# Self products of a graph network: three fp32r products in place of one full fp32 product

**Profile.** The page is one execution under the profiler, slowest core; times in us unless marked ns, Lnnn a source line. Parts: engine busy times, 40 slices in busy tenths (PEclk is TensorE's granted clock), DMA queues, the critical chain, the costliest instruction groups (busy, mean ns, idle before and its releaser), DMA issues.

```text
span 2529.6 us, 33484 instructions
## 1 busy us (share of the span) xinstructions
PE 2048.4 (81%) x10777; PEld 1569.8 (62%) x10777; DVE 1455.7 (58%) x3206; ACT 1146.9 (45%) x2655; POOL 975.2 (39%) x868
## 2 busy tenths in 40 slices
PE   3431266988988978999999997999899899989880
PEld 2421265887888866444444564688688688777760
DVE  8988656887987984777777366222212221364113
ACT  4300242444444443777777443465366456431330
POOL 2002767777777677777100005100000000027556
PEclk9655678999999986999999998999999999979995
DMA  8950052122122142677767143143244234302334
GB/s 316 339 161 1 9 182 60 25 81 64 30 76 64 36 130 79 171 188 196 193 186 185 47 124 90 55 116 108 69 125 119 76 95 128 107 28 75 116 104 117
DMA packets 296210, 282.59 MB, mean 112 GB/s; under 512 B 137552, under 2 KB 272851, under 8 KB 295311
## 3 DMA queue, kind: packets, MB, share of 16 engines
q1 hardware_dynamic: 263093, 266.16, 35.8%
q0 software_dynamic: 31744, 10.55, 2.2%
q10 hardware_dynamic: 1242, 4.25, 0.6%
HBM read 188.27 MB, written 101.43 MB: 115 GB/s over the span
## 4 chain that ended last, share of the span: by engine, by line
PE 54%; DVE 4%; POOL 3%; issue 2%; ACT 2%; DMA 2%; POOLq 0%; ACTq 0%; SPq 0%; DVEq 0%
PE bank L1315 18%; PE bank L1179 7%; PE bank L1172 7%; PE bank L1301 3%; PE bank L1342 3%; PE bank L1227 2%; PE bank L1478 2%; PE bank L1233 2%; POOL xs_d L944 2%; PE bank L1110 2%; PE bank L1488 2%; PE bank L1229 1%; POOL yg L964 1%; PE bank L1273 1%; DVE am L2331 1%
## 5 line engine op out<-in xcount | busy, mean ns | idle before, releaser
L879 POOL DMA_INDIRECT cells<-val,idx x672 | 742.6, 1105 | 441.4 <-DVEq L2240 202.4
L2331 DVE SCALAR_TENSOR_TENSOR am<-row,below_s,RA 128x500 fp32r<-128x500 f32 (+1 forms) x700 | 436.2, 676 | 52.6 <-PE bank L1110 52.1
L1110 PE MATMUL bank<-V,am 128*125 128x260 f32 x2500 | 387.1, 295 | 71.1 <-DVE am L2331 70.1
L1812 ACT ACTIVATE turn<-piece 128x458 fp32r<-128x458 f16 x525 | 306.8, 587 | 217.9 <-PE bank L1315 193.5
L1315 PE MATMUL bank<-turn,Z_hi 125*128 125x458 f32 x1050 | 397.5, 379 | 5.7 <-issue 5.7
L1110 PEld LDWEIGHTS bank<-V,am 128*125 128x125 f32 x2500 | 331.3, 189 | 106.9 <-DVE am L2331 101.2
L1315 PE MATMUL bank<-turn,Z_lo 125*128 125x458 f32 x1050 | 392.5, 374 | 0.0
L1724 ACT ACTIVATE side<-row,plus_s 128x500 f16<-128x500 f32 (+1 forms) x448 | 257.9, 656 | 5.8 <-DVE am L2528 5.7
L927 POOL TENSOR_TENSOR XT_lo<-xT_s,XT_hi 128x250 fp32r<-128x250 f32 x5 | 3.6, 721 | 628.8 <-ACT xT_s L1842 628.8
L2696 DVE TENSOR_TENSOR scaled<-bank,RD 128x458 f32<-128x458 f32 x42 | 24.7, 630 | 353.2 <-PE bank L1315 353.2
L1097 PE MATMUL bank<-V,a 128*125 128x260 f32 x1250 | 198.3, 293 | 31.4 <-ACT a L1627 27.6
(11 more groups left out here) (505 smaller groups left out, 2871.9 us busy)
## 6 DMA issues: line engine op xcount, KB each, us to landing
piece<-cells_t SPq DMA_DIRECT2D x105, 572.5 KB, 3.8
cells<-VR SPq DMA_DIRECT2D x25, 896.0 KB, 16.8
cells<-zeros SPq DMA_DIRECT2D x25, 896.0 KB, 30.8
cells_t<-strip SPq DMA_DIRECT2D x50, 400.0 KB, 4.8
RA<-cells SPq DMA_DIRECT2D x30, 625.0 KB
ring<-cells SPq DMA_DIRECT2D x30, 625.0 KB
cells<-val,idx POOLq DMA_INDIRECT x672
y_d<-ystage SPq DMA_DIRECT2D x38, 224.0 KB
```

Of the source, the lines that this page charges most:

```text
L879: pool.indirect_dma_start(out=cells, out_offset=bass.IndirectOffsetOnAxis(ap=at, axis=0), in_=number, in_offset=None).then_inc(done, 16)
L1110: last = mm(bank[4 + d][0:P, 0:260], am[:, k % NY, d * P:(d + 1) * P], V[:, s, m % HEADS, :], start=i == 0, stop=i == T - 1)
L1812: fn(turn32[:, t % KQ, :], piece[t // KQ][:, t % KQ, :], ACT.Copy).then_inc(t32_rdy, 1)
L2331: stt(am[:, y % NY, 0:n], row1[:, m % 3, 0:n], below_s[:, s, h:h + 1], slot_of(c, s)[:, 0:n], ALU.is_ge, ALU.mult).then_inc(am_rdy, 1)
```

**Starting point.**

| what | value |
|---|---|
| time, median of 3 runs (lowest to highest) | 2537.44 us (2534.03 to 2540.6) |
| the profiled execution's own time | 2531.35 us |
| span of the profiled execution | 2529.6 us |
| mean granted TensorE clock | 0.902 |
| busy: TensorE, VectorE, ScalarE, GpSimd | 81%, 58%, 45%, 39% of the span |
| stretch of the 21 chunks and of the Z stages of the second and third layer | 1640 to 2202 us |
| TensorE busy in that stretch of 562 us | 542.15 us, granted clock 0.98 |

**Computes.**

```python
h = x @ W_in + b_in
for l in range(3):
    agg = segment_sum(h[src], dst) / deg
    h = relu(agg @ W_agg[l] + h @ W_self[l] + b_hid[l])
return h @ W_out + b_out
```

**Modification.** The weights of the self product and the chunk's columns of XT are each split into an fp32r high part (ScalarE copies it) and an fp32r low part (VectorE subtracts the high part). The self product becomes hi x hi + lo x hi + hi x lo: twelve fp32r products per chunk. The weights are split once per layer, the columns once per chunk. Four new buffers lie in room that was free in this stage.

```diff
@@ TensorE
                 pe.wait_ge(z_ev, l * T + (T + 2))
-                pe.wait_ge(ld_wself, l * 16 + 16)
+                pe.wait_ge(w_rdy, l + 1)
...
                     pe.wait_ge(gn_sum, q + 1)
+                    pe.wait_ge(own_rdy, q + 1)
+                    parts = ((Wself_hi, own_hi), (Wself_lo, own_hi), (Wself_hi, own_lo))
                     for f in range(2):
-                        for k in range(2):
-                            last = mm(bank[6 + f][:, 0:CW], Wself[:, k, f * 128:(f + 1) * 128], XT[:, k, bass.ds(g * CW, CW)], start=k == 0, stop=k == 1)
+                        for i, (w, own) in enumerate(parts):
+                            for k in range(2):
+                                last = mm(bank[6 + f][:, 0:CW], w[:, k, f * 128:(f + 1) * 128], own[:, k, :], start=i == 0 and k == 0, stop=i == 2 and k == 1)
                     last.then_inc(gn_mm, 1)
@@ ScalarE
+            def own_high(q, own):
+
+                act.wait_ge(gn_mm, q + 1)
+                fn(own_hi[:, :, :], own, ACT.Copy).then_inc(own_hi_rdy, 1)
+
             with act.Fori(0, 3) as l:
                 for t in range(KQ):
                     widen(l * NG, t)
+                act.wait_ge(gn_mm, l * NG + 1)
+                act.wait_ge(ld_wself, l * 16 + 16)
+                fn(Wself_hi[:, :, :], Wself, ACT.Copy).then_inc(w_hi_rdy, 1)
                 for t in range(T):
                     act.wait_ge(z_mm, l * T + (t + 1))
                     fn(Z_hi[:, t, :], bank[t % 2][0:P, 0:D], ACT.Copy).then_inc(z_hi, 1)
                 with act.Fori(0, NG - 1) as g:
                     for t in range(KQ, T):
                         widen(l * NG + g, t)
+                        if t == 2 * KQ:
+                            own_high(l * NG + g, XT[:, :, bass.ds(g * CW, CW)])
                     for t in range(KQ):
                         widen(l * NG + g + 1, t)
                 for t in range(KQ, T):
                     widen(l * NG + (NG - 1), t)
+                    if t == 2 * KQ:
+                        own_high(l * NG + (NG - 1), XT[:, :, (NG - 1) * CW:NG * CW])
@@ VectorE
                     tt(Z_lo[:, t, :], bank[t % 2][0:P, 0:D], Z_hi[:, t, :].bitcast(FP32), ALU.subtract).then_inc(z_ev, 1)
+                dve.wait_ge(w_hi_rdy, l + 1)
+                tt(Wself_lo[:, :, :], Wself, Wself_hi[:, :, :].bitcast(FP32), ALU.subtract).then_inc(w_rdy, 1)
                 with step.loop(NG, 7) as g:
...
                     dve.tensor_copy(over[:, 2, :], over_rest[:, :]).then_inc(over_ev, 1)
+                    dve.wait_ge(own_hi_rdy, q + 1)
+                    tt(own_lo[:, :, :], XT[:, :, cols], own_hi[:, :, :].bitcast(FP32), ALU.subtract).then_inc(own_rdy, 1)
                     dve.wait_ge(ag_mm, q + 2)
```

More of the change, by code:

```diff
@@ L191, in build_model @@
         Wself = below(2 * D).rearrange("p (k n) -> p k n", k=2)
-        VR, (V,), (_, FW, ring2, hid, ystage, V2, V2a, tab2, onehot2, onehot2f, virt2, virt2s), (_, _, ybuf_a, _, _, _, ybuf_b, _, diagt), (XT, *piece, turn32, Z_lo, Wagg, over_j, over_i, over, over_rest), (xn_all, _, FWA, W1_hi, W1_lo, b2_1, gates1_T), (_, _, yg) = shared(
+        VR, (V,), (_, FW, ring2, hid, ystage, V2, V2a, tab2, onehot2, onehot2f, virt2, virt2s), (_, _, ybuf_a, _, _, _, ybuf_b, _, diagt), (XT, *piece, turn32, Z_lo, Wagg, over_j, over_i, over, over_rest, own_hi, own_lo), (xn_all, _, FWA, W1_hi, W1_lo, b2_1, gates1_T), (_, _, yg) = shared(
             "VR", T * 1040,
@@ L202, in build_model @@
             + [("turn32", [128, KQ, CW], F32R), ("Z_lo", [P, T, D], F32R), ("Wagg", [128, 3, 2, D], FP32), ("over_j", [128, T, 32], F32R),
-               ("over_i", [32, CW], BF16), ("over", [32, 3, D], BF16), ("over_rest", [32, D], FP32)],
+               ("over_i", [32, CW], BF16), ("over", [32, 3, D], BF16), ("over_rest", [32, D], FP32),
+               ("own_hi", [128, 2, CW], F32R), ("own_lo", [128, 2, CW], F32R)],
             [("xn_all", [P, T, D], FP32), ("xn_rest", [128, 2 * CC - T * D], FP32), ("FWA", [128, 8, WS], FP32), ("W1_hi", [128, 8 * 2 * D], F32R),
@@ L213, in build_model @@
             [("XT_hi", [128, 2, 640], F32R), ("XT_lo", [128, 2, 640], F32R), ("hh1_all", [128, 4 * J * P], FP32), ("xsl", [128, XRING, D], FP32)])
-        SC, (_, onehot1), (row1, Eh, EA, O, XC), (row2, R0, R1), (RD, scaled), (wring, _, ysl), (_, xn_s, xT_s) = shared(
+        SC, (_, onehot1), (row1, Eh, EA, O, XC), (row2, R0, R1), (RD, scaled, Wself_hi, Wself_lo), (wring, _, ysl), (_, xn_s, xT_s) = shared(
             "SC", 5980,
@@ L219, in build_model @@
             [("row2", [128, 2, HEADS, 500], FP32), ("R0", [128, 500], FP32), ("R1", [64, 500], FP32)],
-            [("RD", [128, CC], FP32), ("scaled", [128, 2, CW], FP32)],
+            [("RD", [128, CC], FP32), ("scaled", [128, 2, CW], FP32), ("Wself_hi", [128, 2, D], F32R), ("Wself_lo", [128, 2, D], F32R)],
             [("wring", [128, WRING, WS], FP32), ("SC_gap", [128, 4050 - WRING * WS], FP32), ("ysl", [128, YRING, D], FP32)],
@@ L399, in build_model @@
         landed2 = sem("landed2")
+        own_hi_rdy = sem("own_hi_rdy")
+        own_rdy = sem("own_rdy")
+        w_hi_rdy = sem("w_hi_rdy")
+        w_rdy = sem("w_rdy")
         strip_in = [sem(f"strip_in{k}") for k in range(2)]
```

**After the run.** Change in run time: -0.27%.

The changed kernel takes 2527.84 us (median of 10 runs, 2523.39 to 2535.17), the kernel before 2534.23 us (median of 10, 2531.17 to 2540.6). The ratio is 0.9973, interval 0.9960 to 0.9986: 6.8 us less, between 3.5 and 10.1.

What follows compares the result with a forecast made beforehand. TensorE was taken to set the pace in the three graph-network layers. Gains of 12.0 us over 21 chunks less 3.9 us of layer costs gave -8.1 us, 2529.3 us, taken as 2529.5, 8 times in 10 between 2522 and 2537.

Steps and rivals of the forecast that it cites:

- each new product costs the 0.209 us of an aggregation product: Self product on TensorE: twelve fp32r products at 0.209 us take 2.51 us instead of 3.08, removing 0.57 us per chunk.
- the splits of a chunk's columns are off the path: Per chunk, ScalarE's high part (1.2 us) and VectorE's low part fall into idle time, done long before the aggregation ends.
- the split of the weights costs 1.3 us a layer on the path: Z stage: high part ahead of first Z_hi (0.62 us), low part behind last Z_lo (0.69 us); 3.9 us in all.
- late weight load: At a layer's start, the weights might load late; allowed for in the range, with no size of its own.
- kept group boundary: Between groups, a boundary might keep 0.2 us of each gain; allowed for in the range.
- The outcome that was given the largest chance: Whole kernel: faster by over 0.3%, chance 0.50, against 0.42 for within 0.3% and 0.08 for slower.
- The strongest case for a slower kernel: Self product: twelve products run unoverlapped at 0.379 us, 4.5 us a chunk, giving 2571 us; slower at all had chance 0.08.

**Why the prediction was right, and where its terms were off.**

The main cause of the outcome is the chunk: twelve fp32r products take 2.51 us where four full fp32 products took 3.08, and with the aggregation between them a chunk takes 23.41 us instead of 24.01. Over 21 chunks that is 12.6 us. Two runs show that these products set the time. With all the splits kept and the old products put back, the kernel took 2539.87 us where the changed one, run beside it, took 2530.72; by their ratios to the kernel before they are 12.4 us apart (9.2 by the medians). With four more fp32r products in each chunk it took 2544.14 us, 17.0 us above the changed kernel by the ratios (13.4 by the medians).

- The step that each new product costs the 0.209 us of an aggregation product held: 2.51 us for twelve, 3.36 us for sixteen. The gain was forecast at 0.57 us a chunk and is 0.60, because the 100 aggregation products also went from 20.93 to 20.90 us. The Trainium skill ("FP8 and Floating Point Precision", section "TensorE Precision Notes") says that a true fp32 product makes four passes through the array. The trace does not count passes, but it fits: a full product took 0.770 us here, 3.7 times an fp32r product. By that page, and with one pass for an fp32r product, three terms would save a quarter of 3.08 us, an estimate of 0.77 us a chunk. The 0.57 us saved are less, as 0.209 us for each of twelve is more than 0.193 us, a sixteenth of the 3.08.
- The step that the splits of a chunk's columns are off the path held: with all splits kept and the old products put back, a chunk took 24.01 us again. ScalarE's copy was sized at 1.2 us and took 0.952. VectorE's subtraction took 1.113 us, out of idle time. The Trainium skill ("VectorE: DVE Perf Modes", the section on the TRN2 errata) gives (N + 151)/0.96 ns for an fp32 tensor_tensor add, an estimate of 1.111 us for 916 elements and 0.691 us for the 512 of the weights. The trace agrees for this subtraction, with 1.113 and 0.682.
- The step that the split of the weights costs 1.3 us a layer on the path, 3.9 us in all, had the direction right and the size too high. The operations took what was expected, 0.612 and 0.682 us. But the first adds 0.52 us to the chain, as it overlaps the end of the widening ahead of it, and the second 0.53 us, as it starts before the last Z_lo has ended (from there to the aggregation 1.98 us instead of 1.45). That is about 1.0 us in the second and in the third layer, and 3.1 us if the first were like them. In the first layer no such loss shows: from the last chunk of the input product to the first aggregation the changed kernel took 30.2 us and the kernel before 30.4, but over the first 10 us of Z products there the granted clock was 1.00 in the changed kernel and 0.83 before. With the splits kept and the old products put back, where that clock was 0.83 too, it took 31.0 us. That kernel lost 3.6 us in all (1.3 to 5.6); with the split moved off the path the changed kernel gained 5.3 us (8.3 by the medians).
- What the prediction did not have is the first chunk of a layer. Its aggregation takes 22.7 us at a granted clock of 0.92 and 21.2 us at 1.00, and it was slow in 11 of 12 layers with the split on the path and in 3 of 6 without. This fits the difference between 5.3 and 3.1 us, but no run isolated it.
- The late weight load and the kept group boundary, for which the range left room, did not show: in the second and third layer the split of the weights follows the widening at once, and a self product's 2.51 us run straight into the next chunk's 20.90.

The sum by the chain is 12.6 - 3.1 = 9.5 us, or 10.5 us without the first layer's part. The graph-network stage of the changed kernel was 10.2 us shorter than before in one profile and 8.9 us in another, and the times say 6.8 us (3.5 to 10.1) and, in a second set of runs, 8.9 us (5.6 to 12.2). The forecast of 8.1 us lies among them, in part by luck: both of its sizes were off in the same direction (0.6 us of gain too little, 0.8 us of cost too much), and the sum by the chain lies above the 6.8 us by an amount that the runs do not explain. The slow first chunks and a later start of the stage would go that way. The forecast time of 2529.5 us was counted from the 2537.44 us of three runs; ten runs of the kernel before gave 2534.23 us, 3.2 us less, and the gain by the medians was 6.4 us, 1.5 less than forecast. So the measured 2527.84 us lies 1.7 us below the forecast time with a smaller gain, which is luck as well. The outcome that was given the largest chance, faster by over 0.3%, was missed narrowly in these runs (0.27%; 0.35% in the second set). The strongest case for a slower kernel, that the products run one after the other at their record's 0.379 us, did not come: the records overlap, and the step from one to the next is 0.209 us.

**What to carry to other kernels.**

Three fp32r terms in place of full fp32 saved a little under a fifth of the product here (2.51 for 3.08 us): look for it where TensorE sets the pace, and count the splits by where they stand in the chain. A split that is wanted only by a later product should be waited for there: here, having TensorE wait for the weights' split only ahead of the first self product, and ScalarE copy their high part after the last Z_hi, made the gain 14.2 us instead of 8.9 in the same set of runs. A record's duration is no price for a pipelined matmul; the distance between starts, or the piece of the chain divided by its count, is.

**What the runs showed of the hardware.**

The aggregation of a layer's first chunk ran at a granted clock of 0.92 or 0.93 in 14 of 18 layers and took 1.6 us longer than in the other four, where the clock was 1.00; in both cases TensorE had paused for only 1.8 to 2.5 us before it. In the chunks behind it the aggregation took 20.90 to 20.93 us. And one execution differs from the next by more than the whole change is worth, in stages whose code the change does not touch: the graph-network stage began between 1589.0 and 1600.4 us over six profiles. The spans of one pair of profiles, 2529.6 and 2530.1 us, said that nothing had changed.
